# Five of 432 gathers become single-row loads on another queue, and the row buffers go from eighteen to nine

### What is the reference?

```python
e = jnp.stack([tbl_0[ids[:, 0]], ..., tbl_26[ids[:, 26]]], axis=1)       # 2048 x 27 x 128
interactions = jnp.einsum('bfd,bgd->bfg', e, e)[:, _TRIU_I, _TRIU_J]     # 351 pairs a sample
z = jnp.concatenate([e.reshape(B, -1), interactions], axis=1)
h = jnp.concatenate([z, dense_ctx], axis=1)                              # 3456 + 351 + 16 columns
h = jnp.maximum(h @ W_top1 + b_top1, 0.0)                                # 512
h = jnp.maximum(h @ W_top2 + b_top2, 0.0)                                # 256
y = h @ W_top3
```

### What was edited?

The gather of feature 26 is left out in the odd chunks 7, 9, 11, 13 and 15. SyncE fetches those rows instead: it loads 16 ids at a time from SBUF into registers and issues one DMA for each row, 128 for each chunk, into five buffers that are used once; when all 128 have landed it raises a semaphore that TensorE's transpose waits on. GpSimd still waits for the slot and raises its count where a gather is left out. ScalarE issues the ids and the dense loads that SyncE issued. The gathers have nine slots, each used six times in two chunks. TensorE's chunks 6 to 13 are written out, no longer a loop. VectorE waits once more for the constants ahead of its loop.

```diff
-SLOTS = 18
+SLOTS = 9
 AHEAD = 6
+FETCHED = NF - 1
+FETCH_FROM = 3
+FETCHES = NC // 2 - FETCH_FROM
+IDS_AT_ONCE = 16
...
+        fetched = sb("fetched_rows", [P, FETCHES, P])
+        fetch_ids = sb("fetch_ids", [FETCHES, P], t["ids"].dtype)
...
         def _(sp):
+            def fetch(n):
+                for r in range(0, P, IDS_AT_ONCE):
+                    _, rows_of = nc.values_load_multi_w_load_instructions(
+                        fetch_ids[n:n + 1, r:r + IDS_AT_ONCE], engines=[mybir.EngineType.SP],
+                        min_val=0, max_val=t[f"tbl_{FETCHED}"].shape[0] - 1,
+                        skip_runtime_bounds_check_because="ids are row numbers of their tables")
+                    for i, row in enumerate(rows_of):
+                        sp.dma_start(fetched[r + i:r + i + 1, n, :],
+                                     t[f"tbl_{FETCHED}"][bass.ds(row, 1), :]).then_inc(fetched_rows[n], 16)
+                sp.wait_ge(fetched_rows[n], 16 * P)
+                sp.sem_inc(fetched_done, 1)
...
-            with sp.Fori(0, NC // 2 - 1) as m:
-                for par in range(2):
-                    chunk(m, par)
-            for par in range(2):
-                chunk(NC // 2 - 1, par, last=True)
+            odd = t["ids"].rearrange("(m s p) f -> m s p f", s=2, p=P)
+            sp.dma_start(fetch_ids[:, :], odd[FETCH_FROM:, 1, :, FETCHED],
+                         allow_slow_non_contiguous=True).then_inc(fetch_ids_in, 16)
+            sp.wait_ge(fetch_ids_in, 16)
+            for n in range(FETCHES):
+                fetch(n)
...
         def _(pool):
-            def gathers(m, par, first=False):
+            def gathers(m, par, first=False, but=()):
...
                         pool.sem_inc(slots_freed, 1)
+                    if f in but:
+                        continue
...
-            with pool.Fori(1, NC // 2) as m:
+            with pool.Fori(1, FETCH_FROM) as m:
                 for par in range(2):
                     gathers(m, par)
+            with pool.Fori(FETCH_FROM, NC // 2) as m:
+                gathers(m, 0)
+                gathers(m, 1, but=(FETCHED,))
...
-            def turn(m, par, f):
+            def turn(m, par, f, by_fetch=False):
...
-                pe.wait_ge(gathered[slot], (m * USES + use + 1) * 16)
+                source = rows[:, slot, :]
+                if by_fetch and par == 1 and f == FETCHED:
+                    n = m - FETCH_FROM
+                    pe.wait_ge(fetched_done, n + 1)
+                    source = fetched[:, n, :]
+                elif by_fetch and slot == slot_of(1, FETCHED)[0]:
+                    pe.wait_ge(gathered[slot], (m * (USES - 1) + FETCH_FROM + use + 1) * 16)
+                else:
+                    pe.wait_ge(gathered[slot], (m * USES + use + 1) * 16)
...
         def _(act):
+            def load_ids(par, c):
+                act.wait_ge(x_turned, (c - 1) * NF)
+                act.dma_start(idx[par][:, :], ids[c]).then_inc(idx_in[par], 16)
+
+            def load_dense(c):
+                for j in range(Q):
+                    act.dma_start(packed[FP * j:FP * j + FP, NPAIR:NPAIR + DENSE],
+                                  dense[c, j]).then_inc(dense_in, 16)
...
                     if g == 5:
                         pairs_high(c - 1)
+                        load_dense(c)
+                        if not last:
+                            load_ids(par, c + 2)
...
             def first_chunk():
+                act.wait_ge(cleared, 1)
+                load_dense(0)
...
+                load_ids(0, 2)
```

More of the change, by code:

```diff
@@ L112, in mlp_tower @@
         ident_in, consts_in, cleared = sem("ident_in"), sem("consts_in"), sem("cleared")
+        fetch_ids_in, fetched_done = sem("fetch_ids_in"), sem("fetched_done")
+        fetched_rows = [sem(f"fetched_rows{n}") for n in range(FETCHES)]
         dense_in, slots_freed = sem("dense_in"), sem("slots_freed")
@@ L163, in _ @@
         def _(sp):
[L164 to L172, removed]
+            def fetch(n):
[9 more added lines that the diff above has]
+                sp.sem_inc(fetched_done, 1)
+            sp.dma_start(idx[0][:, :], ids[0]).then_inc(idx_in[0], 16)
             sp.dma_start(ident[:, :], t["ident"]).then_inc(ident_in, 16)
-            load_ids(0, 1, 1)
+            sp.dma_start(idx[1][:, :], ids[1]).then_inc(idx_in[1], 16)
             w2_tiles = t["W_top2"].rearrange("(t k p) n -> t p k n", p=P, k=H1 // H2)
@@ L228, in _, with turn_group @@
                 gathers(0, par, first=True)
-            with pool.Fori(1, NC // 2) as m:
+            with pool.Fori(1, FETCH_FROM) as m:
                 for par in range(2):
                     gathers(m, par)
+            with pool.Fori(FETCH_FROM, NC // 2) as m:
+                gathers(m, 0)
+                gathers(m, 1, but=(FETCHED,))
         @block.tensor
         def _(pe):
-            def turn(m, par, f):
+            def turn(m, par, f, by_fetch=False):
                 slot, use = slot_of(par, f)
-                pe.wait_ge(gathered[slot], (m * USES + use + 1) * 16)
+                source = rows[:, slot, :]
[7 more added lines that the diff above has]
+                    pe.wait_ge(gathered[slot], (m * USES + use + 1) * 16)
                 if f % GROUP == 0 and not (isinstance(m, int) and m == 0 and par == 0 and f == 0):
                     pe.wait_ge(x_low, (m * 2 + par) * NG + f // GROUP)
-                nc.tensor.transpose(xt[:, f % GROUP, :], rows[:, slot, :], ident[:, :]).then_inc(x_turned, 1)
-            def turn_group(m, par, g):
+                nc.tensor.transpose(xt[:, f % GROUP, :], source, ident[:, :]).then_inc(x_turned, 1)
+            def turn_group(m, par, g, by_fetch=False):
                 for f in features(g):
-                    turn(m, par, f)
+                    turn(m, par, f, by_fetch)
             def fc1(m, par, fs, first=False):
@@ L319, in before, with chunk @@
                 return (m, 0) if par else (m - 1, 1)
-            def chunk(m, par, first=False, last=False):
+            def chunk(m, par, first=False, by_fetch=False):
                 c = 2 * m + par
@@ L333, in chunk @@
                     if g >= QUADS // 2:
-                        turn_group(*ahead)
+                        turn_group(*ahead, by_fetch)
                     fc1(m, par, fs[:part], first)
@@ L369, in last_chunk @@
                     if q in LAST_GROUPS:
-                        turn_group(m, 1, LAST_GROUPS[q])
+                        turn_group(m, 1, LAST_GROUPS[q], by_fetch=True)
                     if q == 2:
@@ L373, in last_chunk @@
                 fc1(m, 1, [8, 9])
-                turn_group(m, 1, 4)
+                turn_group(m, 1, 4, by_fetch=True)
                 fc1(m, 1, [10, 11, 12])
@@ L377, in last_chunk @@
                 fc1(m, 1, [13])
-                turn_group(m, 1, 5)
+                turn_group(m, 1, 5, by_fetch=True)
                 fc1_pairs(m, 0, c - 1)
@@ L381, in last_chunk @@
                 turn_h1(c - 1)
-                turn_group(m, 1, 6)
+                turn_group(m, 1, 6, by_fetch=True)
                 fc1(m, 1, [15, 16])
@@ L399, in _ @@
             chunk(0, 1, first=True)
-            with pe.Fori(1, NC // 2 - 1) as m:
+            with pe.Fori(1, FETCH_FROM) as m:
                 for par in range(2):
                     chunk(m, par)
-            chunk(NC // 2 - 1, 0)
+            for m in range(FETCH_FROM, NC // 2 - 1):
+                for par in range(2):
+                    chunk(m, par, by_fetch=True)
+            chunk(NC // 2 - 1, 0, by_fetch=True)
             last_chunk()
@@ L456, in h1_copy, with chunk @@
                 nc.scalar.copy(th[:, :, :], misc_turn).then_inc(h1t_high, 1)
-            def chunk(m, par, first=False):
+            def chunk(m, par, first=False, last=False):
                 c = 2 * m + par
@@ L506, in _ @@
                     chunk(m, par)
-            chunk(NC // 2 - 1, 0)
+            chunk(NC // 2 - 1, 0, last=True)
             last_chunk()
@@ L627, in _ @@
             chunk(0, 1, first=True)
+            dve.wait_ge(consts_in, CONSTS)
             with dve.Fori(1, NC // 2 - 1) as m:
```

### What did one profiled run look like?

How to read it: one execution, slowest core, us unless ns; L and a number is a source line. 1 busy time by engine, 2 the same in 40 slices (tenths; PEclk the granted TensorE clock), 3 DMA queues, 4 the chain that set the end, 5 groups by cost and what they waited for, 6 DMA issues and landing times.

```text
span 581.5 us, 9652 instructions
## 1 busy us (share of the span) xinstructions
PE 529.1 (91%) x2689; PEld 486.7 (84%) x2689; DVE 317.8 (55%) x799; ACT 255.4 (44%) x745; POOL 414.4 (71%) x436
## 2 busy tenths in 40 slices
PE   2879899898999989999998999989899999989986
PEld 1769799797998979889897988979798898979784
DVE  6776536465463645646364564636556463656581
ACT  6975345253434525343352444434244443526351
POOL 6777777777777777777777777777777777777500
PEclk9999899999999999999999999999999999999995
DMA  7882111111111111121111112111111111111100
GB/s 221 269 241 66 55 52 54 54 51 54 53 54 53 52 54 51 50 56 54 51 53 52 54 50 56 50 56 50 56 50 54 51 54 54 53 51 55 41 2 1
DMA packets 24531, 37.60 MB, mean 65 GB/s; under 512 B 12865, under 2 KB 13777, under 8 KB 24513
## 3 DMA queue, kind: packets, MB, share of 16 engines
q0 software_dynamic: 13824, 28.34, 16.9%
q1 hardware_dynamic: 10688, 9.05, 5.2%
HBM read 37.35 MB, written 0.01 MB: 64 GB/s over the span
## 4 chain that ended last, share of the span: by engine, by line
PE 60%; POOL 14%; DMA 12%; issue 7%; ACT 3%; DVE 2%; POOLq 1%; SPq 0%; DVEq 0%
POOL rows L222 14%; PE acc L256 13%; PE acc L257 11%; PE acc L258 10%; PE gram L269 8%; DMA rows<-in_tbl_dram,idx 8%; PE x_turned_bank L241 6%; DMA arena<-in_w_dram 3%; PE acc L288 2%; PE acc L292 2%; PE acc L289 2%; PE misc L299 1%; ACT w_high L423 1%; PE misc L314 1%; PE misc L310 1%
## 5 line engine op out<-in xcount | busy, mean ns | idle before, releaser
L222 POOL DMA_INDIRECT rows<-in_tbl_dram,idx x432 | 414.2, 959 | 133.5 <-issue 109.7
L256 PE MATMUL acc<-w_high,x_split 128*128 128x512 f32 x432 | 197.9, 458 | 2.4 <-DVE x_split L516 2.4
L257 PE MATMUL acc<-w_low,x_split 128*128 128x512 f32 x432 | 173.6, 402 | 0.0
L258 PE MATMUL acc<-w_high,x_split 128*128 128x512 f32 x432 | 172.9, 400 | 0.0
L435 ACT ACTIVATE arena<-gram 32x108 f32<-32x108 f32 x512 | 128.6, 251 | 71.7 <-PE gram L269 61.5
L538 DVE TENSOR_TENSOR arena<-gram,arena 32x108 f32<-32x108 f32 x512 | 135.6, 265 | 30.1 <-ACT arena L435 24.5
L516 DVE TENSOR_TENSOR x_split<-x_turned_bank,x_split 128x512 fp32r<-128x512 f32 (+1 forms) x112 | 75.2, 671 | 127.9 <-ACT x_split L414 127.9
L256 PEld LDWEIGHTS acc<-w_high,x_split 128*128 128x128 f32 x432 | 132.6, 307 | 4.0 <-DVE x_split L516 2.9
L257 PEld LDWEIGHTS acc<-w_low,x_split 128*128 128x128 f32 x432 | 134.7, 312 | 0.4
L258 PEld LDWEIGHTS acc<-w_high,x_split 128*128 128x128 f32 x432 | 131.7, 305 | 0.5
L241 PE MATMUL x_turned_bank<-ident,rows 128*128 128x128 f32 x432 | 82.5, 285 | 41.8 <-DMA rows<-in_tbl_dram,idx 37.5
(11 more groups left out here) (42 smaller groups left out, 256.7 us busy)
## 6 DMA issues: line engine op xcount, KB each, us to landing
arena<-in_w_dram SPq DMA_DIRECT2D x27, 256.0 KB, 3.6
rows<-in_tbl_dram,idx POOLq DMA_INDIRECT x432, 2.5
packed<-in_dense_ctx_dram SPq DMA_DIRECT2D x64, 2.0 KB
arena<-in_w_tail_dram SPq DMA_DIRECT2D x2, 256.0 KB, 3.7
arena<-in_W_top_dram SPq DMA_DIRECT2D x2, 256.0 KB, 3.9
idx<-in_ids_dram SPq DMA_DIRECT2D x16, 13.5 KB
arena<-in_w_tail_dram SPq DMA_DIRECT2D x1, 224.0 KB, 3.8
b<-in_b_top_dram SPq DMA_DIRECT2D x1, 128.0 KB, 4.2
```

The source lines that it names most:

```text
L222: nc.gpsimd.indirect_dma_start(rows[:, slot, :], None, t[f"tbl_{f}"], bass.IndirectOffsetOnAxis(ap=idx[par][:, f:f + 1], axis=0),).then_in ...
L256: nc.tensor.matmul(acc[par][:, :], xh, w1h[:, f, :], start=f == 0, stop=False)
L257: nc.tensor.matmul(acc[par][:, :], xh, w1l[:, f, :], start=False, stop=False)
L258: nc.tensor.matmul(acc[par][:, :], xl, w1h[:, f, :], start=False, stop=False)
```

### What were the times without the change?

| | before |
|---|---|
| median of 3 runs | 581.73 us (580.53 to 582.91) |
| profiled execution, its own time | 583.29 us |
| span of the profile | 581.5 us |
| TensorE matmul busy | 529.1 us (91%) |
| GpSimd busy | 414.4 us (71%), 432 gathers of 959 ns in the mean |
| VectorE, ScalarE busy | 317.8 us (55%), 255.4 us (44%) |

### Did it help?

New time over old: 0.992, so faster.

The changed kernel takes 577.58 us (median of 5 runs, 575.98 to 578.09) against 581.73 us before (median of 5 runs, 580.53 to 583.01). The ratio is 0.992 with a 95% interval of 0.989 to 0.994: about 0.8% faster. In a later set, on a chip with 21 runs of before beside it, it took 578.20 us against 582.63, ratio 0.992 (0.989 to 0.996).

The account below looks back on a forecast made before the run. GpSimd's stream of gathers was taken as the bound; four gathers of 1.25 us ahead of chunk 15's awaited gather give 5.0 us, taken as 4.5 after semaphore work, hence 577.3 us, range 575.0 to 581.5.

Parts of the forecast that it names:

- GpSimd bounds the kernel: GpSimd's gathers, 1.25 us apart and never held over 0.3 us, set the pace up to chunk 15's first group.
- Four gathers count, not five: Gathers of chunks 7, 9, 11 and 13 lie ahead of the last awaited gather, chunk 15's behind: 4 x 1.25 = 5.0 us.
- 4.5 us of gain: Forecast gain on GpSimd's stream: 5.0 us for four gathers, less a little for remaining semaphore work.
- "little": Deduction from 5.0 to 4.5 us for semaphore work staying on GpSimd where each gather is left out.
- Nine slots suffice: In TensorE's gap from 520.35 to 527.63 us six or seven gathers start, fewer than nine, so GpSimd keeps pace.
- ScalarE pays nothing for the issues: Moved dense and ids issues cost ScalarE about 2.2 us a chunk; at 44% busy, nothing was charged.
- SyncE is in time: SyncE issues 640 one-row loads from about 42 us until chunk 15's last group near 545 us, and should be in time.
- allowance of 0.79 us: Time SyncE has for each of 640 row loads between about 42 and 545 us.
- The estimate of 0.46 us plus register loads: SyncE's expected cost per row: 1.84/4 = 0.46 us as for a dense load, with register loads on top.
- The way to the other side: SyncE's rows at 0.9 us each land last near 618 us, kernel near 640 us; slower by over 0.5% 0.16.
- 25 us of tail: Time assumed from the last rows landing near 618 us to the kernel's end near 640 us.

Follow-up runs that it names:

- seven fetches: Changed kernel with feature 26 of chunks 3 and 5 also fetched by SyncE: 576.57 us against 582.63 before, again 576.71 against 581.97.
- four fetches: Changed kernel with chunk 15's gather of feature 26 back on GpSimd: 577.00 us against 582.63 before, ratio 0.991.
- eight fetches: Changed kernel with feature 26 of chunks 1, 3 and 5 also fetched by SyncE: 616.22 us in one run.

### Why was the prediction right?

The main cause: GpSimd's stream of indirect DMAs sets when chunk 15 can begin, and the change takes four gathers of 1.25 us out of that stream ahead of chunk 15. With only those gathers left out of the old kernel (and the fifth, of chunk 15) and nothing in their place it took 576.7 us against 581.8; with the whole change but all gathers put back it took 582.4. The measured time was 577.58 us, against 581.73; the prediction said 577.3.

- **GpSimd bounds the kernel.** In the profile before it never waited over 0.3 us for a slot, and TensorE still waited for rows at the start of chunk 15. Held: the gather that chunk 15 waited for started at 514.39 us instead of 517.87 in the profile, and leaving out 56 gathers instead of five took the time down to 551.1 us, where TensorE, 95% busy, became the bound. In eleven profiles of nine kernels that gather started anywhere from 511.4 to 520.6 us, and ScalarE's copy of chunk 15's transposed pair products, 10 to 14 us before the end, always followed 49.9 to 50.8 us behind it. The Trainium skill, "Perfetto Trace Analysis", DMA Optimizations, says that where descriptor generation is the bottleneck, spreading the DMAs over the engines that can issue them may help. By that advice the time can fall once another issuer takes transfers over, and the runs agree (577.58 us against 581.73).
- **Four gathers count, not five.** Put back on GpSimd, chunk 15's gather left the time where it was: 577.0 us against 578.2 for the changed kernel beside it, and 578.2 against 578.3 once both are set to one granted clock. Chunk 15's gather starts after the one that chunk 15's first group waits for. The prediction added that from there only TensorE's own work and the tail run, and that is not quite so: in two profiles of the changed kernel TensorE waited 0.21 and 0.96 us for one more gather, near 543 us. That gather too lies ahead of the fifth, so the count of four stands.
- **4.5 us of gain.** The medians say 4.15 us, and the difference at one clock is 3.9. The ideal, 4 x 1.25 = 5.0 us, shows where the gathers are left out and nothing replaces them: 4.8 at one clock, with an error of 0.4, and there the semaphore work stays too. The remaining 0.9 us (+- 0.4) is what the replacement seems to cost. With all gathers back on GpSimd and the rest of the change kept, the kernel was 0.6 us slower than before by the medians and 1.3 us at one clock. So the "little" taken off was for the wrong thing, and that it fits so well is in part luck: the prediction charged the semaphore work left on GpSimd, and the price lies with the fetches, the issues on ScalarE, the written-out loop, or several of them. Which one was not separated. In the one profile with all gathers back the gathers themselves took 2.2 us more of GpSimd than before; single profiles differ that much without the fetches too.
- **Nine slots suffice.** With nine slots as the only edit the time was 581.4 us against 581.8 and no wait exceeded 0.3 us. But the cushion is thinner: in one of two profiles of the changed kernel GpSimd waited 1.4 us for a slot at 49 us, and in one of two with seven fetches 1.2 us at 257 us; in the profile of the kernel before, never.
- **ScalarE pays nothing for the issues.** Half settled. The four loads at its start delayed its first copy from 4.71 to 6.76 us, which the prediction missed. Moving them behind the weights gave the delay back (4.96 us) and no time: 579.3 us, and 578.7 against 578.3 at one clock. The issues within the chunks were not tried alone.
- **SyncE is in time.** 0.50 us a row, waits and register loads included, against an allowance of 0.79 us; the last row was issued by 373 us and its set was transposed at 546.6. It began at 51 us, not at 42. The estimate of 0.46 us plus register loads was close. The Trainium skill, "DMA: Bandwidth & Descriptors", Rules for kernel authors, says to coalesce many small transfers into one large. By that advice 640 loads of 512 bytes should cost more than five gathers. They do, 322 us of SyncE's stream in place of about 6 us of GpSimd's. The time fell all the same, since SyncE is off the path: after its last row it still waits 200.1 us for the final store.
- **The way to the other side.** The prediction named late rows as the strongest way to a slower kernel, with a time near 640 us. The mechanism is real: with an eighth set, wanted at 72 us and landing at 113 us, TensorE stood still for 41.8 us and the kernel took 616.2 us. It did not fire in the change because the first set, which by 0.50 us a row is there near 115 us, is wanted only at 277 us. The 25 us of tail in that sum are too few: in the profile before 36 us pass from the transposes of chunk 15's last group at 545.4 us to the end. No run had its last rows late.

What stays open: why two more fetches brought about 1.2 us instead of 2.5. Both profiles with seven fetches show waits of GpSimd for slots (0.6 us in the one, 1.2 us in the other) and gathers of 2 us and more, but a profile with four fetches has as many long gathers, and no run isolates the cause.

### What carries over to other kernels?

When one engine's stream of issues sets the pace, look for an engine that idles to the end and can do the same work more slowly: here 0.50 us a row on an idle queue cost about 1 us in all, as long as each set landed before it was wanted. Write the deadline of each set beside its landing time; a set that missed stopped the consumer for the whole difference (41.8 us). Count only the work that lies ahead of the last wait on that stream, and look at the granted clock of each run when the effect is below 1%.

### What did the hardware show that I had not expected?

**The granted clock hides effects of this size.** Runs of the kernel before took 579.3 to 586.1 us, those under 580.2 us all at a mean clock of 0.993 or more, those above 583 us, but for one, at 0.979 to 0.988. The windows of the kernel with eight fetches show the two levels around TensorE's long stop (us; busy of each engine with its count; granted clock; DMA share; GB/s):

```profile
73.00:113.00 40.00, 0.00 (x0) 0.00 (x0) 0.19 (x1) 0.82 (x1) 5.07 (x6) 0.55 0.04 11
114.00:117.00 3.00, 3.00 (x9) 2.33 (x9) 0.56 (x1) 0.48 (x1) 0.95 (x1) 0.50 0.11 25
119.00:125.00 6.00, 6.00 (x34) 5.52 (x32) 1.26 (x3) 2.29 (x5) 3.78 (x4) 1.00 0.18 38
```

With TensorE idle the clock fell to 1.2 GHz (0.55 in the mean of that stretch), stayed there while the work began again (0.50), and was back at 2.4 GHz by 119 us. A matmul of 512 columns took 0.63 us at 0.50 and 0.40 us at 1.00.

**Some gathers are long.** In all profiles, that of before included, nearly every chunk has one gather of about 1.2 to 1.4 us in place of 0.94, at its second or third feature. In some profiles it reaches 2 us and more in some chunks, as at 106 us with seven fetches:

```profile
105.17 0.94 POOL L226 DMA_INDIRECT rows<-in_tbl_dram,idx  x1 [0.31 <-issue]
106.42 2.41 POOL L226 DMA_INDIRECT rows<-in_tbl_dram,idx  x1 [0.30 <-issue]
```

Where GpSimd is the bound, each such excess makes every later gather late. Summed over a profile it was about 6.6 us before, 6.6 and 8.2 us in two profiles of the changed kernel, 10.0 us with four fetches, and 10.5 and 9.9 us with seven. What makes them long was not found.
